# The offset convolution with three row shifts on 96 partitions and four images in four column tiles

## The diff under test

The padded image is also written to DRAM (`pad_dram`) in four parts as it is normalized. For each unit three DMAs load its four rows, shifted by 0, 1 and 2 rows, of all four images to 96 partitions (three shifts times 32 channels) of one buffer, `rows3`. The offset convolution is then 3 column taps, each of four matmuls of 96 rows by 32 columns of weights, one for each image, written to its own 32 partitions of PSUM. They are issued at steps 1, 3 and 5 of a unit, where one of 9 taps stood at each of steps 0 to 8. The first load of a group waits until all of the padded image is stored. The far path reads the same loads, and its semaphores are shared between the groups to make room for the new ones.

```diff
@@ -65,7 +65,7 @@
 PLACE = {"xw": NWIN * HP, "yw": NWIN * HP, "hb": NWIN * HP}
 WEIGHT = {"wq": 2 * P, "wkv": NB * HEADS * KV, "kvb": NB * HEADS * KV, "wos": NB * 4 * HEADS, "osb": 4 * HEADS, "qb": 2,
-          "pb": 1, "wp": P, "rel": NG * QK, "wof": K2 * P, "bof": 1, "bom": 1, "wcb": K2 * P, "wcv": 3 * C, "cb": 1, "gam": 1,
+          "pb": 1, "wp": P, "rel": NG * QK, "wof3": 3 * CO, "bof": 1, "bom": 1, "wcb": K2 * P, "wcv": 3 * C, "cb": 1, "gam": 1,
           "bet": 1}
...
@@ -100,6 +100,7 @@
         kvs_dram = nc.dram_tensor("kvs_dram", (NWIN // UW, 4, NG, 2, 4 * WS, WS * KV), F32).ap()
         x1_dram = nc.dram_tensor("x1_dram", (G, P, HW), F32).ap()
         y_dram = nc.dram_tensor("y_dram", (G, P, HW), F32).ap()
+        pad_dram = nc.dram_tensor("pad_dram", (NB, C, PADW * PADW), F32).ap()
         x_table = nc.dram_tensor("x_table", (NB, H, W * 2 * C), F32).ap()
         x_entries = x_table.rearrange("n y (x f) -> (n y x) f", f=2 * C)
         kv_entries = kv_table.rearrange("n y (x f) -> (n y x) f", f=2 * KV)
...
@@ -191,9 +192,11 @@
         seld = sel[:, 0:SSPAN["seld"][1]].rearrange("p (a k x) -> p a k x", a=2, k=K2)
         selm = sel[:, SSPAN["selm"][0]:SSPAN["selm"][1]].rearrange("p (k c) -> p k c", k=K2)
         y_sb = sb("y_sb", [P, 2, UN])
+        rows3 = sb("rows3", [3 * C, NB, TS * PADW])
         outside = sb("outside", [P, G * NU])
-        is_far = sb("is_far", [P, 3, NU])
+        is_far = work[:, 0:3 * NU].rearrange("p (a n) -> p a n", a=3)
         far_rank = sb("far_rank", [P, NU + 1], I32)
+        far_base = sb("far_base", [P, 1])
         mvy = sb("mvy", [P, G, 2])
         bn = sb("bn", [P, 8])
...
@@ -239,11 +244,15 @@
         xcol_ready, xtab_mm, xtab_ready = each("xcol_ready"), each("xtab_mm"), each("xtab_ready")
         xtab_stored = [[sem(f"xtab_stored{g}{u}") for u in range(2)] for g in range(G)]
-        f_cof, f_ev, f_off, f_turned, f_dist, f_hat, f_idx = (each(n) for n in (
+        def both(name):
+            return [sem(name)] * G
+
+        f_cof, f_ev, f_off, f_turned, f_dist, f_hat, f_idx = (both(n) for n in (
             "far_cof", "far_off_ev", "far_off", "far_turned", "far_dist", "far_hat", "far_idx"))
-        f_gath = [[sem(f"far_gathered{g}{r}") for r in range(TS)] for g in range(G)]
-        f_used, f_val, f_valt, f_valt_ev, f_y_mm, f_y, f_stat, f_stored, f_done = (each(n) for n in (
+        f_gath = [[sem(f"far_gathered{r}") for r in range(TS)]] * G
+        f_used, f_val, f_valt, f_valt_ev, f_y_mm, f_y, f_stat, f_stored, f_done = (both(n) for n in (
             "far_used", "far_val", "far_valt", "far_valt_ev", "far_y_mm", "far_y", "far_stat", "far_stored", "far_done"))
+        f_rows = both("far_rows")
         far_meet = [sem(f"far_meet{g}") for g in range(G)]
         bn_mm, bn_dve, bn_act = sem("bn_mm"), sem("bn_dve"), sem("bn_act")
         y_loaded = [sem(f"y_loaded{u}") for u in range(4)]
...
@@ -280,13 +289,16 @@
         def far_units(eng, turn, body):
             with eng.Fori(0, NU) as i:
-                rank = eng.value_load(far_rank[0:1, bass.ds(i, 1)], min_val=0, max_val=NU)
+                rank = eng.value_load(far_rank[0:1, bass.ds(i, 1)], min_val=0, max_val=G * NU)
                 with eng.If(rank > 0):
-                    body(i, eng.value_load(far_rank[0:1, bass.ds(i, 1)], min_val=1, max_val=NU))
+                    body(i, eng.value_load(far_rank[0:1, bass.ds(i, 1)], min_val=1, max_val=G * NU))
                 eng.sem_inc(turn, 1)
         def far_path(eng, turn, g, chunk, body, init=()):
+            if g == 0:
+                for s, n in init:
+                    eng.sem_inc(s[g], n)
             count = eng.value_load(far_rank[0:1, NU:NU + 1], min_val=0, max_val=NU)
             with eng.If(count > 0):
                 if chunk:
...
@@ -297,8 +309,6 @@
                             chunk(i * 2 + u, u)
                 eng.drain().then_inc(far_meet[g], 1)
                 eng.wait_ge(far_meet[g], len(ENG))
-                for s, n in init:
-                    eng.sem_inc(s[g], n)
                 far_units(eng, turn, body)
             eng.sem_inc(turn, 1)
...
@@ -430,9 +440,25 @@
                         sp.dma_start(x1_dram[g, :, (k - 1) * 1024:k * 1024], o1[:, 1 - u]).then_inc(x1_stored[1 - u], 16)
                 sp.wait_ge(proj_ready, g * 32 + 32)
                 sp.dma_start(x1_dram[g, :, HW - 1024:HW], o1[:, 1]).then_inc(x1_stored[1], 16)
+                for r in range(4):
+                    sp.wait_ge(pad_ready, g * 4 + r + 1)
+                    if r == 0:
+                        sp.wait_ge(borders, g + 1)
+                    rows = slice((r * H // 4 + 2 * (r > 0)) * PADW, ((r + 1) * H // 4 + (2 if r < 3 else 4)) * PADW)
+                    sp.dma_start(pad_dram.rearrange("b c k -> (b c) k")[:, rows], bbuf[:, rows]).then_inc(pad_stored, 16)
                 for u in range(2):
                     sp.wait_ge(x1_stored[u], 128 * (g + 1))
                 meet(sp, "sp")
+
+                def conv_rows(n, i, first=False):
+
+                    if not first:
+                        sp.wait_ge(cof_mm, n)
+                        sp.sem_inc(sp_turn, 1)
+                    for dr in range(3):
+                        sp.dma_start(rows3[dr * C:(dr + 1) * C],
+                                     pad_dram.rearrange("b c k -> c b k")[:, :, bass.ds((i * TS + (dr + 1)) * PADW, TS * PADW)])\
+                          .then_inc(rows3_loaded, 16)
                 def channels(n):
...
@@ -453,12 +479,22 @@
                     sp.sem_inc(sp_turn, 1)
                     sp.dma_start(y_dram[g, :, bass.ds(i * UN, UN)], y_sb[:, u, :]).then_inc(y_stored[u], 16)
+                sp.wait_ge(pad_stored, 64 * (g + 1))
+                conv_rows(g * NU, 0, first=True)
+                conv_rows(g * NU + 1, 1)
                 channels(g * NU)
+                conv_rows(g * NU + 2, 2)
                 channels(g * NU + 1)
-                with sp.Fori(0, NU // 2 - 1) as i:
+                with sp.Fori(0, NU // 2 - 2) as i:
                     for u in range(2):
+                        conv_rows(i * 2 + (g * NU + u + 3), i * 2 + (u + 3))
                         channels(i * 2 + (g * NU + u + 2))
                         store_y(i * 2 + (g * NU + u), i * 2 + u, u)
+                for u in range(2):
+                    if u == 0:
+                        conv_rows(g * NU + NU - 1, NU - 1)
+                    channels(g * NU + NU - 2 + u)
+                    store_y(g * NU + NU - 4 + u, NU - 4 + u, u)
                 for u in range(2):
                     store_y(g * NU + NU - 2 + u, NU - 2 + u, u)
                 for u in range(2):
...
@@ -476,6 +512,10 @@
                         sp.sem_inc(sp_turn, 1)
                 def body(i, rank):
+                    for dr in range(3):
+                        sp.dma_start(rows3[dr * C:(dr + 1) * C],
+                                     pad_dram.rearrange("b c k -> c b k")[:, :, bass.ds((i * TS + (dr + 1)) * PADW, TS * PADW)])\
+                          .then_inc(f_rows[g], 16)
                     sp.wait_ge(f_stat[g], rank)
                     sp.sem_inc(sp_turn, 1)
                     sp.dma_start(y_dram[g, :, bass.ds(i * UN, UN)], y_sb[:, 0, :]).then_inc(f_stored[g], 16)
...
@@ -1025,8 +1067,9 @@
                 dve.wait_ge(std_ready, 2 * g + 2)
                 dve.reciprocal(rstd[:, :], rstd[:, :])
                 dve.drain()
-                dve.tensor_scalar(pad[:, 2:H + 2, 2:W + 2], pad[:, 2:H + 2, 2:W + 2], mv[:, 0:1], rstd[:, 0:1],
-                                  ALU.subtract, ALU.mult)
+                for r in range(0, H, H // 4):
+                    part = pad[:, r + 2:r + H // 4 + 2, 2:W + 2]
+                    dve.tensor_scalar(part, part, mv[:, 0:1], rstd[:, 0:1], ALU.subtract, ALU.mult).then_inc(pad_ready, 1)
                 meet(dve, "dve")
                 def split_off(n, i):
...
@@ -1107,8 +1150,11 @@
                     dve.tensor_copy(is_far[:, 3 - at, :step], is_far[:, at, :step])
                     at, step = 3 - at, 2 * step
                 dve.drain()
-                dve.tensor_tensor(far_rank[:, 0:NU], is_far[:, at], is_far[:, 0], ALU.mult)
+                dve.scalar_tensor_tensor(out=far_rank[:, 0:NU], in0=is_far[:, at], scalar=far_base[:, 0:1], in1=is_far[:, 0],
+                                         op0=ALU.add, op1=ALU.mult)
                 dve.tensor_copy(far_rank[:, NU:], is_far[:, at, NU - 1:])
+                dve.drain()
+                dve.tensor_tensor(far_base[:, :], far_base[:, :], is_far[:, at, NU - 1:], ALU.add)
                 meet(dve, "dve")
                 def chunk(n, u, first=False):
...
@@ -1381,16 +1427,18 @@
                         pe.wait_ge(proj_ready, g * 32 + k - 3)
                     pe.matmul(ps[:, k % 4, :], w("wp"), img[:, k * CH:(k + 1) * CH], start=True, stop=True).then_inc(proj_mm, 1)
                 meet(pe, "pe")
-                def offset_tap(n, i, k):
```

(42 more changed lines are left out.)

## What the kernel has to compute

```python
# x: (8, 32, 128, 128) after attention, residual and normalization
off = conv2d(x, w_off, padding=1) + b_off          # w_off: (27, 32, 3, 3)
o1, o2, m = split(off, 3, axis=1)
offset, mask = concat(o1, o2), sigmoid(m)          # dy, dx for each of 9 taps
val = bilinear(x, position + tap + offset) * mask  # (8, 32, 9, 128, 128)
out = einsum('bckhw,ock->bohw', val, w) + b        # w: (32, 32, 3, 3)
# then batch norm and relu
```

## Baseline

| | before |
|---|---|
| time, median of 3 | 7211.32 us (7210.74 to 7212.91) |
| the profiled execution | 7215.24 us, its span 7213.5 us |
| TensorE matmul busy | 5401.0 us (75%) |
| VectorE busy | 4843.3 us (67%) |
| ScalarE busy | 3505.5 us (49%) |
| offset taps L1389 | 700.7 us in 1152 instructions (two for each of 576 matmuls) |
| final taps L1402 | 577.9 us in 1152 instructions |
| Abs on ScalarE L746 | 1187.6 us in 1152 |
| VectorE L1058 and L1062 | 794.6 and 797.5 us in 1152 each |

### One profiled run, no edit

The page is one execution under the profiler, slowest core; times in us unless marked ns, Lnnn a source line. Parts: engine busy times, 40 slices in busy tenths (PEclk is TensorE's granted clock), DMA queues, the critical chain, the costliest instruction groups (busy, mean ns, idle before and its releaser), DMA issues.

```text
span 7213.5 us, 165451 instructions
## 1 busy us (share of the span) xinstructions
PE 5401.0 (75%) x58678; PEld 3063.8 (42%) x58679; DVE 4843.3 (67%) x7343; ACT 3505.5 (49%) x5547; POOL 2354.4 (33%) x2465
## 2 busy tenths in 40 slices
PE   5488888876688888885478888886588888888400
PEld 4255555543344444443345555554244444444200
DVE  6257676766688888887517666766578888888322
ACT  1366666642455555553156666663255555555201
POOL 0147777774000000000027777777200000000160
PEclk9799999986899999998789999997699999999755
DMA  4434444432100000001534444442300000000216
GB/s 165 123 95 103 101 98 102 97 65 67 55 15 15 15 15 15 13 13 74 139 112 96 102 99 99 101 97 33 104 12 14 14 14 15 15 15 15 106 44 233
DMA packets 614689, 490.84 MB, mean 68 GB/s; under 512 B 408224, under 2 KB 531104, under 8 KB 591392
## 3 DMA queue, kind: packets, MB, share of 16 engines
q1 hardware_dynamic: 494880, 399.88, 19.5%
q0 software_dynamic: 70144, 76.69, 5.0%
q10 hardware_dynamic: 49536, 12.58, 0.8%
HBM read 328.88 MB, written 134.81 MB: 64 GB/s over the span
## 4 chain that ended last, share of the span: by engine, by line
PE 36%; DVE 15%; issue 12%; DVEq 10%; POOL 9%; DMA 7%; ACT 7%; SPq 3%; ACTq 1%; PEldq 0%; POOLq 0%; PEld 0%
PE ps L1389 9%; POOL work L524 7%; PE ps L1321 6%; PE ps L1443 5%; DVEq L1059 3%; PE ps L1274 3%; SPq L448 2%; ACT work L746 2%; PE ps L1416 2%; POOL abuf L562 2%; DVE work L980 2%; DVE work L974 2%; DVE mx L978 2%; PE ps L1237 2%; PE ps L1426 2%
## 5 line engine op out<-in xcount | busy, mean ns | idle before, releaser
L524 POOL DMA_INDIRECT work<-kv_table,idx_st x2048 | 2045.7, 999 | 922.9 <-issue 649.0
L746 ACT ACTIVATE work<-ps 128x1024 f32<-128x1024 f32 x1152 | 1187.6, 1031 | 1222.4 <-PE ps L1443 1137.5
L1321 PE MATMUL ps<-work,bbuf 128*128 128x256 f32 x4096 | 1118.4, 400 | 276.7 <-ACT work L659 269.5
L544 POOL COPY small<-bbuf 128x512 f32 (+1 forms) x256 | 157.0, 614 | 2903.2 <-PE ps L1416 2754.6
L1058 DVE TENSOR_SCALAR work<-work 128x1024 f32<-128x1024 f32 x1152 | 794.6, 690 | 314.0 <-ACT work L746 314.0
L1321 PEld LDWEIGHTS ps<-work,bbuf 128*128 128x128 f32 x4096 | 714.0, 193 | 524.9 <-issue 441.2
L1443 PE MATMUL ps<-chan,sel 128*64 128x256 bf16 x9216 | 741.6, 284 | 254.0 <-DMA chan<-bbuf 125.6
L666 ACT ACTIVATE bbuf<-ps 128x512 f32<-128x512 f32 x1024 | 612.7, 599 | 540.3 <-PE ps L1321 477.7
L1443 PEld LDWEIGHTS ps<-chan,sel 128*64 128x64 bf16 x9216 | 422.0, 111 | 1041.3 <-ACT work L746 762.2
L1062 DVE TENSOR_TENSOR abuf<-work 128x512 f32<-128x512 f32 x1152 | 797.5, 692 | 90.2 <-issue 8.5
L1389 PE MATMUL ps<-bbuf,wgt 128*128 (+1 forms) x1152 | 700.7, 693 | 34.9 <-DVEq L275 34.9
(11 more groups left out here) (182 smaller groups left out, 7338.0 us busy)
## 6 DMA issues: line engine op xcount, KB each, us to landing
bbuf<-rows_dram SPq DMA_DIRECT2D x128, 1024.0 KB, 5.3
kv_table<-work SPq DMA_DIRECT2D x32, 1024.0 KB, 5.3
bbuf<-wpos_dram SPq DMA_DIRECT2D x256, 128.0 KB
work<-kv_table,idx_st POOLq DMA_INDIRECT x2048
chan<-bbuf SPq DMA_DIRECT2D x768, 32.0 KB, 1.8
y_dram<-y_sb SPq DMA_DIRECT2D x65, 256.0 KB, 2.0
abuf<-x SPq DMA_DIRECT2D x8, 2048.0 KB, 14.0
kvs_dram<-abuf SPq DMA_DIRECT2D x512, 32.0 KB
```

Of the source, the lines that this page charges most:

```text
L524: pool.indirect_dma_start(gat[:, u, s, :], None, kv_entries, bass.IndirectOffsetOnAxis(ap=idx_st[:, u, s:s + 1], axis=0))\
L746: act.activation(far[:, j % 2], ps[:, 2 + j % 2 * 2:4 + j % 2 * 2, :].rearrange("p a s -> p (a s)"), ACT.Abs).then_inc(far_ready, 1)
L1321: last = pe.matmul(ps[:, 5 + q % 2, f * UC:(f + 1) * UC], arow[:, v, (2 * q + f) * W:(2 * q + f + 1) * W], hat[:, v, 1, :], start=True, st ...
```

## Measured

Faster: a run takes 3.0% less time than it did.

The changed kernel takes 6993.82 us, median of 4 runs (6986.67 to 6997.69), beside 7212.11 us for the kernel before in the same session. The ratio is 0.9696, 95% interval 0.9679 to 0.9713. The profiled execution has a span of 6984.9 us, 228.6 us less than the 7213.5 us of before.

What follows compares the result with a forecast made beforehand. The prediction took TensorE's order of work to bound half of a unit's steps where the change acts. It summed 7211 - 288 + 80 = 7003 us and predicted 7000 us, 8 times in 10 between 6920 and 7090 us.

Steps and rivals of the forecast that it cites:

- Which engine bounds the steps: In half of a unit's steps TensorE sets 1.98 us against VectorE's 1.38 us; a removed tap returns at most 0.60 us.
- The new tap's duration: In the offset convolution, a new tap's four matmuls run side by side in about an old tap's time, 1.25 us.
- The way to a slower kernel: In the taps, 96 by 32 matmuls do not overlap, giving about 7290 us; slower by over 0.2% had chance 0.13.
- The gain of a unit: First four steps save about 1.5 us, the next five 3.0 us; 4.5 us in 64 units make 288 us.
- The store of the padded image: At each group's start the first load waits 45 to 60 us for 8.9 MB; adds 40 us per group, 80 us in all.
- The loads of a unit: Loading a unit's rows, 0.8 MB, has most of a unit to hide in.
- The sum: Whole kernel: 7211 us less 288 us from the units plus 80 us at the group starts, 7003 us.

## Afterwards

### Why the prediction was right on the time and where its steps missed

- **Which engine bounds the steps: right, and the main cause.** The prediction said that half of a unit's steps are paced by TensorE at 1.98 us, because each carries a tap of the offset convolution, and that VectorE's 1.38 us is the pace without one. Replacing nine taps by three took the mean unit from 45.92 us to 41.86 us. With nine taps of the new form put back on the changed kernel the units took 46.67 us and the kernel 7314.83 us. With the old nine taps back and the new data movement kept (its loads cut to 320 of 528 values) they took 46.02 us and the kernel 7265.84 us. So three new taps in place of nine old ones are worth 267 us of the 7212 us. At the full clock a unit took 45.25 us with nine old taps, 44.8 us with nine new ones and 41.1 us with three: most of the gain is the number of taps that TensorE has to run between the matmuls that the other engines wait for. The 1.98 us were one of several such steps, which took 1.94 to 2.14 us.
- **The new tap's duration: right.** Four fp32 matmuls of 96 by 32 over 512 positions, one in each column tile, took 1.09 to 1.19 us together at the full clock, where one old tap took 1.15 to 1.25 us. The way to a slower kernel, that they do not overlap, did not come. It was priced too low: one instruction of either form took 0.66 us at the median, so twelve of the new matmuls one after another would have cost about 12 x 1.15 = 13.8 us by this estimate, and not the 10.4 us of nine old taps. The Trainium skill, page "TensorEngine Tiling (Array Packing)", section "Key Properties", says that tiles operate independently and can run matmuls in parallel; the trace agrees, with eight instructions of 0.66 us median in 1.09 us.
- **The gain of a unit: a term sized too large.** Forecast were 4.5 us, 1.5 us in the first four steps and 3.0 us in the next five; measured were 4.06 us in the mean. In two units at the full clock, up to step 4 the difference was 1.1 us and from step 5 to step 10 it was 3.2 us; 0.2 us was lost again later, which leaves 4.12 us. The unit whose steps the prediction quotes had started at the low clock (1.2 GHz; its first tap took 1.91 us). Its first step was 3.47 us long and not 2.06 us, as the timeline of the kernel before shows:

```profile
2010.47 1.02 ACT L746 ACTIVATE work<-ps 128x1024 f32<-128x1024 f32 x1 [9.73 <-PE ps L1443]
...
2013.94 1.02 ACT L746 ACTIVATE work<-ps 128x1024 f32<-128x1024 f32 x1 [2.44 <-PE ps L1443]
```

Against the 1.97 us that VectorE's copy and two passes take, this is 1.5 us, the size of the term. Units that start at the low clock stayed when the taps went: the mean unit was 0.67 us longer than one at the full clock before and 0.73 us after. On 64 units the term was 288 us and measured 260 us.
- **The store of the padded image: the step that failed.** Forecast were 45 to 60 us for 8.9 MB, at 150 to 200 GB/s, because one load of 2 MB landed after 14.0 us; the sum used some 47 us. The store took 22.3 us, 400 GB/s. The 14.0 us were the median landing time of single loads that were in flight four at a time. The first four, in the kernel before:

```profile
L317 SPq DMA_DIRECT2D abuf<-x x4: 328/432/484, 14.1 to 15.5; - x4
...
DMA to landing us min/median/max: 7.3/11.8/20.7
```

They were issued from 14.1 to 15.5 us and the slowest landed 20.7 us after its issue: 8.4 MB in at most 22 us, which is 380 GB/s and could be read before the change. A group started 16 us later and not 40 us: 2.4 us to the store, 22.3 us of store, 6.0 us of first load and 5.4 us of taps, where 20 us had stood. Storing the image a second time cost 41 us in two groups, and 2 x 22.3 us are 44.6 us, so the store is on the path, at that smaller size. The Trainium skill, page "Perfetto Trace Analysis", section "Roofline", gives about 435 GB/s as the bound of a core's 16 DMA engines; the 400 GB/s of this trace lie below it.
- **The loads of a unit: right.** They were said to hide in a unit. The old taps with three loads of 0.5 MB in all beside them made units of 46.02 us, 0.10 us more than without. With the full 0.8 MB and nine new taps a unit at the full clock took 44.8 us, less than the 45.25 us of before.
- **The sum.** Forecast were 288 us less 80 us, measured in the traces 260 us less 32 us. Two misses, of 28 us in the gain and 48 us in the cost, took each other back for the larger part. That the predicted 7000 us stands so close to 6993.82 us is partly luck.

### What to carry to other kernels

Read the pace of a loop's steps with and without the work in question: a removed instruction gives back the difference of the two paces and not its own duration, and nothing where another engine already sets the pace. Where units start at different clocks, as almost half of them did here before the change, take that difference from both kinds. Read the rate of a transfer from all transfers in flight together, bytes over first issue to last landing, since the landing time of one among several understates it: here 150 GB/s for one load beside 380 GB/s for the four.

### What the runs showed of the hardware

- Four stores of 2.2 MB each, issued within 7.3 us, moved 8.9 MB from SBUF to DRAM in 22.3 us, 400 GB/s, and again in 22.3 us when repeated.
- The form of the taps went with the granted clock: nine taps of 128 by 128 gave 0.96 in the units, nine of 96 by 32 in four column tiles at the same steps 0.92, three of them 0.93. At the end of one unit of the changed kernel TensorE's clock fell to its lower level (0.50 of 2.4 GHz, 1.2 GHz) after 2 us in which it ran nothing, the 0.00 in the first row; in another the fall came 5 us after such a pause:

```profile
2300.00:2302.00 2.00, 0.00 (x0) 0.00 (x0) 1.91 (x5) 0.00 (x0) 0.00 (x0) 0.96 0.21 52
2302.00:2304.00 2.00, 1.94 (x67) 1.97 (x75) 2.00 (x5) 0.00 (x0) 0.00 (x0) 0.50 0.20 49
```

Some low stretches of the changed kernel reach 8 us into the next unit: such a unit took 43.9 us where one at the full clock took 41.1 us. With nine new taps a unit took 44.8 us at the full clock, and 24 of 30 took longer. One tap more at step 0 of a unit, narrow or wide, cost 0.2 to 0.3 us at the full clock and left the mean clock at 0.92 to 0.93. The cause was not found.
- VectorE's product of two SBUF halves (L1105) took 0.99 us where GpSimd's copy had begun just before it, and 0.69 us elsewhere, as the timeline of the changed kernel shows:

```profile
2270.74 0.61 POOL L585 COPY small<-bbuf 128x512 f32 x1 [1.65 <-PE ps L1464]
2270.90 0.99 DVE L1105 TENSOR_TENSOR abuf<-work 128x512 f32<-128x512 f32 x1
...
2273.16 0.69 DVE L1105 TENSOR_TENSOR abuf<-work 128x512 f32<-128x512 f32 x1
```

The Trainium skill, page "SBUF — State Buffer", section "Who interferes with whom", says that a VectorE operation with two inputs in SBUF contends with a GpSimd operation that reads SBUF. The trace agrees: beside the copy the product took 0.30 us longer here.
